# A first edge layer with 23 raw slots and 25 groups gathered ahead, its work buffers packed into a smaller area

### Which function is being tuned?

```python
h = jnp.maximum(_layernorm(x, axis=-1), 0.0)
# layer 0: rows h[dst] @ W.T, times edge_weight, are summed into the rows src
support = jnp.einsum('ni,oi->no', h, W)
x = x + jax.ops.segment_sum(support[dst] * edge_weight[:, None], src, num_segments=N)
h = jnp.maximum(_layernorm(x, axis=-1), 0.0)
# layer 1: rows h[src] are summed into the rows dst, then the MLP
agg = jax.ops.segment_sum(h[src], dst, num_segments=N)
h1 = (h + agg) @ W1 + b1
h1 = relu((h1 - mean(h1, 0)) * rsqrt(var(h1, 0) + 1e-5) * gamma + beta)
x = x + relu(h1 @ W2 + b2)
```

### Which lines change?

The ring of raw rows in layer 0 has 23 slots in place of 16, and 25 groups (100 gathers) are issued ahead of the first scatter in place of 15 (60 gathers). The 96 gathers that are left are spread over the same 45 turns, so most turns hold two gathers. The slots are paid for in SBUF: the second half of `arena_r` is cut down to what the later stages use, layer 0's summed rows and weighed rows move into the first half, and three small node tensors move into `arena`. As the turns of a 23-slot ring can't be looped over 49 groups, ScalarE's and VectorE's steps of layer 0 are written out. The number of gathers, scatters and all arithmetic stay.

```diff
-    RING = (16, 8)
-    LEAD = (15, 8)
+    RING = (23, 8)
+    LEAD = (25, 8)
...
-        node_rstd = sb("node_rstd", [P, CHUNKS, ROWS])
-        node_std = sb("node_std", [P, CHUNKS, ROWS])
-        node_shift = sb("node_shift", [P, CHUNKS, ROWS])
...
-        arena_r = sb("arena_r", [P, 2 * WEIGHTS_R], F32R)
+        ARENA_R = WEIGHTS_R + 2 * KB * CHUNK + 8 * CHUNK
+        arena_r = sb("arena_r", [P, ARENA_R], F32R)
...
-        sums_at = before_at + 2 * QUAD * P
+        assert before_at + 2 * QUAD * P <= ARENA_R
+        sums_at = 4 * SLOT
...
-        rows_hi = [carve(arena_r, at, QUAD, D)[0] for at in (sums_at + 2 * KB * QUAD * P, 0)]
-        rows_lo = [carve(arena_r, at, QUAD, D)[0] for at in (SLOT, 2 * SLOT)]
+        rows_hi = [carve(arena_r, at, QUAD, D)[0] for at in (0, SLOT)]
+        rows_lo = [carve(arena_r, at, QUAD, D)[0] for at in (2 * SLOT, 3 * SLOT)]
...
+        node_at = bn_at + KB * D
+        node_rstd, node_at = carve(arena, node_at, CHUNKS, ROWS)
+        node_std, node_at = carve(arena, node_at, CHUNKS, ROWS)
+        node_shift, node_at = carve(arena, node_at, CHUNKS, ROWS)
...
-                turns(act, GROUPS + 1, 1, 3, lambda t: edges(l, t), per=l.ring)
+                if l.n == 0:
+                    for t in range(GROUPS + 1):
+                        edges(l, Turn(0, 0, t))
+                else:
+                    turns(act, GROUPS + 1, 1, 3, lambda t: edges(l, t), per=l.ring)
...
-                passes = (GROUPS - first - (AHEAD + 2)) // l.ring
+                passes = (0, (GROUPS - first - (AHEAD + 2)) // l.ring)[l.n]
...
-                looped(passes, l.ring * (EDGE + NODE * l.n), edge_pass)
+                if passes:
+                    looped(passes, l.ring * (EDGE + NODE * l.n), edge_pass)
```

More of the change, by code:

```diff
@@ L140, in gnn_program @@
         same_before = [carve(arena_r, before_at + s * QUAD * P, QUAD, P)[0] for s in range(2)]
-        sums_at = before_at + 2 * QUAD * P
+        assert before_at + 2 * QUAD * P <= ARENA_R
+        sums_at = 4 * SLOT
         summed_hi, summed_lo = (carve(arena_r, sums_at + s * KB * QUAD * P, KB, QUAD * P)[0] for s in range(2))
-        assert sums_at + 2 * KB * QUAD * P + SLOT <= 2 * WEIGHTS_R and 3 * SLOT <= WEIGHTS_R
-        rows_hi = [carve(arena_r, at, QUAD, D)[0] for at in (sums_at + 2 * KB * QUAD * P, 0)]
-        rows_lo = [carve(arena_r, at, QUAD, D)[0] for at in (SLOT, 2 * SLOT)]
-        assert RING[1] <= 8 and RING[0] >= 16 and ROWS * D == SLOT
+        assert sums_at + 2 * KB * QUAD * P <= WEIGHTS_R
+        rows_hi = [carve(arena_r, at, QUAD, D)[0] for at in (0, SLOT)]
+        rows_lo = [carve(arena_r, at, QUAD, D)[0] for at in (2 * SLOT, 3 * SLOT)]
+        assert RING[1] <= 8 and RING[0] >= 22 and ROWS * D == SLOT
         agg_in = [carve(arena, s * SLOT, ROWS, D)[0] for s in range(LOADS)]
@@ L160, in gnn_program @@
         cov = [carve(arena, bn_at + k * D, D)[0] for k in range(KB)]
-        assert bn_at + KB * D <= SLOTS * SLOT
+        node_at = bn_at + KB * D
+        node_rstd, node_at = carve(arena, node_at, CHUNKS, ROWS)
+        node_std, node_at = carve(arena, node_at, CHUNKS, ROWS)
+        node_shift, node_at = carve(arena, node_at, CHUNKS, ROWS)
+        assert node_at <= RING[0] * SLOT
         w1_hi = carve(arena_r, 0, KB, HID)[0]
```

### What does the profiler show before the change?

How to read it: one execution, slowest core, us unless ns; L and a number is a source line. 1 busy time by engine, 2 the same in 40 slices (tenths; PEclk the granted TensorE clock), 3 DMA queues, 4 the chain that set the end, 5 groups by cost and what they waited for, 6 DMA issues and landing times.

```text
span 3989.1 us, 58593 instructions
## 1 busy us (share of the span) xinstructions
PE 3528.1 (88%) x17911; PEld 3007.3 (75%) x17911; DVE 2164.4 (54%) x5128; ACT 2165.5 (54%) x3631; POOL 1029.7 (26%) x801
## 2 busy tenths in 40 slices
PE   0477876688787689999999999999999999999999
PEld 0377776577666567778888888888888888888888
DVE  0466665476565578845555455455455555545544
ACT  0355554233322299946666656666666666665665
POOL 6288888688877700000000000000000000000000
PEclk9888888788888899999999999999999999999999
DMA  9977776577777799812212212211211221221220
GB/s 340 308 188 193 184 195 131 138 168 165 160 159 154 155 350 359 330 42 74 68 63 68 74 63 64 78 63 63 79 63 63 73 69 63 69 73 63 64 78 32
DMA packets 172581, 517.35 MB, mean 130 GB/s; under 512 B 26133, under 2 KB 78352, under 8 KB 166576
## 3 DMA queue, kind: packets, MB, share of 16 engines
q1 hardware_dynamic: 96160, 412.93, 30.0%
q0 software_dynamic: 75264, 102.81, 15.4%
q10 hardware_dynamic: 1072, 0.76, 0.1%
HBM read 361.58 MB, written 206.03 MB: 142 GB/s over the span
## 4 chain that ended last, share of the span: by engine, by line
PE 59%; POOL 19%; issue 9%; DMA 7%; ACT 5%; DVE 1%; ACTq 0%; POOLq 0%; SPq 0%; DVEq 0%
PE ps_a L1208 27%; PE ps_b L1222 18%; PE ps_b L1223 9%; POOL x_table L496 7%; POOL agg_table L496 6%; POOL arena L486 6%; DMA x_table<-in_x 4%; ACT arena L625 4%; PE ps_a L1192 2%; DMA agg_table<-arena,scatter_now 1%; DMA x_table<-arena,scatter_now 1%; ACT arena_r L643 1%; PE ps_b L1119 0%; DMA arena<-x_table,gather_ids 0%; PE ps_b L1108 0%
## 5 line engine op out<-in xcount | busy, mean ns | idle before, releaser
L1208 PE MATMUL ps_a<-arena_r 128*128 128x512 f32 (+1 forms) x4704 | 1198.3, 393 | 1.5 <-DVE arena_r L1031 1.5
L1222 PE MATMUL ps_b<-arena_r 128*128 128x512 f32 x3128 | 1138.1, 399 | 0.1
L1039 DVE TENSOR_TENSOR arena_r<-arena,arena_r 128x512 fp32r<-128x512 f32 (+1 forms) x784 | 540.2, 689 | 960.4 <-ACT arena_r L682 960.4
L677 ACT ACTIVATE arena<-ps_a,bn_bias,bn_scale 128x512 f32<-128x512 f32 (+1 forms) x784 | 607.2, 774 | 779.8 <-PE ps_a L1208 779.6
L1208 PEld LDWEIGHTS ps_a<-arena_r 128*128 128x128 f32 x4704 | 835.8, 188 | 178.7 <-ACT arena_r L668 1.9
L1223 PE MATMUL ps_b<-arena_r 128*128 128x256 f32 x3128 | 875.5, 280 | 0.0
L1222 PEld LDWEIGHTS ps_b<-arena_r 128*128 128x128 f32 x3128 | 587.8, 188 | 132.5 <-issue 0.4
L1223 PEld LDWEIGHTS ps_b<-arena_r 128*128 128x128 f32 x3128 | 590.5, 189 | 26.8
L682 ACT ACTIVATE arena_r<-arena 128x512 fp32r<-128x512 f32 (+1 forms) x784 | 495.0, 631 | 71.8 <-ACT arena L677 0.4
L1119 PE MATMUL ps_b<-arena,arena_r 128*128 128x256 f32 x1568 | 410.6, 428 | 0.0
L625 ACT ACTIVATE arena<-arena,norm_now 128x256 f32<-128x256 f32 (+1 forms) x782 | 405.2, 595 | 3.5 <-DVE norm_now L930 3.5
(11 more groups left out here) (116 smaller groups left out, 3879.2 us busy)
## 6 DMA issues: line engine op xcount, KB each, us to landing
arena<-x_table SPq DMA_DIRECT2D x291, 512.0 KB, 3.7
arena<-agg_table SPq DMA_DIRECT2D x194, 512.0 KB, 5.2
x_table<-in_x SPq DMA_DIRECT2D x10, 5000.0 KB, 32.5
agg_table<-zeros SPq DMA_DIRECT2D x40, 1250.0 KB, 5.3
out<-zeros SPq DMA_DIRECT2D x97, 512.0 KB, 6.0
arena<-in_x,gather_ids POOLq DMA_INDIRECT x196, 5.1
x_table<-arena,scatter_now POOLq DMA_INDIRECT x196, 4.0
arena<-x_table,gather_ids POOLq DMA_INDIRECT x196, 2.9
```

The source lines that it names most:

```text
L677: act.activation(hid[m % 2][:, 0:w], ps_a[:, 2 + m % 2, 0:w], ACT.Relu, scale=bn_scale[:, m:m + 1], bias=bn_bias[:, m:m + 1]).then_inc(hid ...
L1039: dve.tensor_tensor(hid_lo[m % 4][:, 0:w], hid[m % 2][:, 0:w], hid_hi[m % 4][:, 0:w].bitcast(F32), ALU.subtract).then_inc(hid_lo_ready, 1)
L1208: ins = pe.matmul(ps_a[:, 2 + m % 2, 0:w], w_part[:, kb, cols], h_part[:, kb, 0:w], start=(t == 0), stop=(t == len(terms) - 1))
L1222: pe.matmul(ps_b[0:p, r, :], hid_hi[m % 4][:, cols], w2, start=(m == 0), stop=(m == MB - 1), skip_group_check=True)
```

### How fast was the old version?

| | |
|---|---|
| time, median of 3 runs | 3991.4 us (3989.78 to 3992.15) |
| time of the profiled execution | 3991.25 us |
| its span | 3989.1 us |
| granted TensorE clock, mean | 0.946 |
| TensorE matmul busy | 3528.1 us, 88% |
| VectorE, ScalarE busy | 2164.4 us, 2165.5 us (54% each) |
| GpSimd busy | 1029.7 us, 26% |
| chain that ended last: PE, POOL, issue, DMA, ACT | 59%, 19%, 9%, 7%, 5% |

### What did the forecast say?

GpSimd's instruction stream was taken to bound layer 0 after the copy. From 3991.4 us, minus 51 for 40 gathers, plus 5 beside the copy and 3 for landings, gives 3948 us; predicted 3949 us, range 3934 to 3968 us.

### Faster or slower?

The edit saved 0.58% of the run time.

| | before | after |
|---|---|---|
| time, median | 3991.78 us (3989.78 to 3995.0, 4 runs) | 3967.12 us (3966.72 to 3970.04, 4 runs) |
| ratio, 95% interval | | 0.9942 [0.9931, 0.9954] |
| span of the profiled execution | 3989.1 us | 3965.0 us |
| first scatter of layer 0 starts | 170.50 us | 170.54 us |
| second turn of scatters starts | 186.58 us | 201.76 us |

The change is faster by 0.58%, some 23 us by the ratio; 42 us were forecast. Layer 0 holds nearly all of it: 22.5 us of the 24.1 us between the two spans lie between the first scatter of layer 0 and the first gather of layer 1.

What follows compares the result with a forecast made beforehand.

Steps and rivals of the forecast that it cites:

- 5 us allowed for the gathers beside the copy: Copy of x: 40 more gathers share its DMA engines, so layer 0's first scatter starts an estimated 5 us later.
- 36 gathers fewer at 1.28 us: Turns of layer 0: each gather moved out saves 0.978 us plus a 0.30 us gap; 40 give back 51 us.
- 3 us allowed for landings: Layer 0's turns: the wait for a turn's last scatter to land comes nearer and costs 3 us over the layer.
- GpSimd's own stream: Layer 0 after the copy: GpSimd's four scatters and about three gathers a turn bound it; arithmetic follows.
- move into idle time: Before 170 us: GpSimd idles 75.3 us behind the copy, and 40 more gathers at 1.28 us fit there.
- the legs of the copy: Copy of x: first two legs took 34.45 and 37.53 us, the last 32.34; 7.3 us for some 60 gathers.
- the landing at 4.29 us: End of a turn: last scatter lands 4.29 us after issue began; its issue, two gathers and gaps fill 4.5 us.
- New places and written-out steps: Layer 0: the buffers' new places and the written-out steps should cost nothing.
- The way to end slower that the prediction named: Layer 0: turn stays 11.6 us through landing or TensorE's loop, copy ends 15 us later; about 4006 us; slower: 0.04.

### Why was the prediction right in direction and wrong in size?

A turn is four scatters, the gathers that follow them, and a wait until the scatters have landed. The main cause of the 23 us: turns 2 to 42 of layer 0 became 31.4 us shorter with 36 gathers fewer in them, and the 40 gathers issued earlier put 15.1 us of backlog in front of the second turn. Both were forecast better, and each makes about half of the shortfall:

| stretch of layer 0 | forecast | measured |
|---|---|---|
| the end of the copy and the first turn: 5 us allowed for the gathers beside the copy, one gather fewer | +5 - 1.3 = +3.7 us | +15.1 us |
| turns 2 to 42, 36 gathers fewer at 1.28 us, 3 us allowed for landings | -46 + 3 = -43 us | -31.4 us |
| the last turns, three gathers fewer | -3.8 us | -6.2 us |
| sum | -43 us | -22.5 us, of 24.1 us between the spans |

**What bounds.** GpSimd's own stream was said to bound layer 0, with arithmetic behind it. That holds: after the change ScalarE still waits 4.6 us a turn for a landing, and the turns fell from 11.63 us to 10.73 us once they held two gathers in place of three.

**The gathers were said to move into idle time for an estimated 5 us. This step failed.** GpSimd was idle for 75.3 us behind the copy, but the DMA engines were not. The rows of busy time by stretch say so, in the columns DMA share and GB/s, of the kernel after (before it read 0.98 and 336 up to 170 us):

```profile
0.00:170.00 170.00, 35.89 (x204) 31.04 (x204) 33.29 (x115) 28.52 (x57) 102.92 (x117) 0.99 0.98 335
170.00:200.00 30.00, 0.00 (x0) 0.00 (x0) 4.11 (x14) 0.00 (x0) 8.52 (x6) 0.50 1.04 333
```

40 gathers are 5.2 MB, and at the 333 to 335 GB/s of these rows that is 15.7 us. The first turn grew by 15.1 us, from 16.1 to 31.2 us. With 20 groups ahead it took 23.7 us and with 15 again 16.2 us. The prediction read the cost off the legs of the copy, of which the first two were 7.3 us longer than if they had been like the last, and put that down to 60 gathers. But by 80 us only 1.6 MB, the bytes of 12 gathers, had moved on GpSimd's queue: a packet of the copy was 20 times as large as one of the gathers, and the DMA engines sent as many of one as of the other. With 60 gathers ahead some 30 were still waiting when the copy ended, and with 100 some 70, so the 40 more didn't move the copy's end at all (first scatter at 170.50 us before, at 170.54 us after). The cost stood behind it, as a backlog on the queue that the first scatters use too. The Trainium skill says in "DMA: Bandwidth & Descriptors", Queues, rings and completion order, that a DMA engine goes round its queues packet by packet; the trace agrees (228 packets against 231 from 40 to 80 us). What a packet holds was 55 KB for contiguous pieces and 1 KB for strided rows.

That being served earlier doesn't make the gathers free was shown by a copy in interleaved 1 KB rows: each gather then landed after 6.1 us and no backlog was left, but the copy ended 18 us later, and the second turn started at 198.63 us in place of 201.76 us. In that form the copy gave up only 46 GB/s to gathers that got 99, by an estimate 0.18 us for each gather and not 0.38. So the price of 15 us is that of the contiguous copy, where the kernels with 20 and with 15 groups ahead bear it out; that the second turn came within 3 us of the same place is partly luck.

**Each gather taken out of the turns was said to give back 1.28 us. It gave 0.87 us; this step failed too, for as much.** Turns 2 to 42 lost 36 gathers and 31.4 us, where 1.28 us each would be 46. Two things took the rest. A turn can't get shorter than its landing: from the start of its last scatter to the next turn's first takes 4.70 us with no gather, and in the mean 5.91 us with three and 4.82 us with two, so the third gather bought 1.09 us, and further ones would buy little. The prediction had put the landing at 4.29 us from the chain, and left out the 0.8 us between a landing and the next scatter (3.83 us of landing and 4.70 us in all, in the turn with no gather).

And the part from the first scatter of a turn to its last grew by 0.19 us, from 5.73 to 5.92 us. That is the third scatter, which took 1.77 us in the mean in place of 1.57. It is stretched where it starts while VectorE runs an instruction with two inputs in SBUF, and so is a gather. The whole timeline of a turn after the change:

```profile
464.09 1.67 DVE L795 SCALAR_TENSOR_TENSOR arena_r<-arena,info_now,arena_r 128x256 fp32r<-128x256 f32 x4
...
465.34 1.85 POOL L499 DMA_INDIRECT x_table<-arena,scatter_now  x1 [0.30 <-issue]
...
469.07 0.66 DVE L787 TENSOR_TENSOR arena_r<-arena_r,before 128x512 fp32r<-128x512 f32 x1
469.36 1.26 POOL L489 DMA_INDIRECT arena<-in_x,gather_ids  x1 [0.30 <-issue]
```

Before, the turns are longer and the same VectorE instructions are over when the scatter and the gather start:

```profile
467.52 1.67 DVE L788 SCALAR_TENSOR_TENSOR arena_r<-arena,info_now,arena_r 128x256 fp32r<-128x256 f32 x4
...
469.77 1.56 POOL L496 DMA_INDIRECT x_table<-arena,scatter_now  x1 [0.30 <-issue]
...
472.62 0.65 DVE L780 TENSOR_TENSOR arena_r<-arena_r,before 128x512 fp32r<-128x512 f32 x1
473.67 1.02 POOL L486 DMA_INDIRECT arena<-in_x,gather_ids  x1 [0.30 <-issue]
```

With VectorE's masking product (line 787 above) run twice, the gather kept its 1.26 us and the kernel its time (3967.8 us), since the second product ran after the gather's start. With the four comparisons run twice, gathers started during a comparison or during the masking product, took 1.19 us in the mean in place of 1.09 us, and the kernel took 3975.4 us. So it is what VectorE runs when GpSimd starts a transfer that stretches it, and not all that runs beside it. (Before, it was the fourth scatter that started during the comparisons, 1.72 us in the mean against 1.58 after; what that one gained fell into the part that the landing bounds.) The Trainium skill, "SBUF — State Buffer", Who interferes with whom, says that a tensor_scalar can enter a mode that takes the port pair shared with GpSimd, and that a VectorE instruction with two SBUF inputs contends with a GpSimd instruction that reads SBUF. The traces agree: gathers took 1.20 to 1.25 us when started during a comparison, which is a tensor_scalar, and 1.25 to 1.29 us during the masking product, which has two SBUF inputs; scatters started during VectorE's product with one input in PSUM kept 1.58 to 1.62 us.

**The wait for landings was allowed 3 us.** Idle time before a scatter rose from 0.300 to 0.331 us, which is 5.0 us over the 160 scatters of turns 3 to 42. Right in kind.

**New places and written-out steps were said to cost nothing.** Right: with 15 groups ahead and all the rest of the change the ratio was 0.9994 [0.9985, 1.0004].

**Left out of the sum:** the last turns shrank from 83.3 to 77.1 us, by 2.4 us more than their three gathers were put at. VectorE waited there for late gathers five times, 36.4 us in all, and after the change three times, 25.8 us (640 to 720 us).

The way to end slower that the prediction named had both effects in it. It put 15 us on the end of the copy; the 15 us came, but behind the copy, whose end stood still. And it made the landing the limit of a turn: that came too, but at 10.2 to 10.3 us, which the turns with no gather take, and not at 11.6 us, so that most of the gain in the turns stayed.

### What carries over to other kernels?

Before moving transfers into an engine's idle time, look at the DMA share of that same stretch: if it is near 1, the transfers cost their bytes there, here 0.38 us for each 128 KB beside a contiguous copy, and what is won is only the issue time that they no longer take later. Such a cost needn't show where it arises; look for it behind the big transfer, in the first landing on the queue that piled up. Ask also whether the queue of the moved transfers already has a backlog there: a bigger one then leaves the big transfer's end where it was. And a loop that waits for a landing has a floor (here 4.7 us from the issue of the last scatter): count the work that still covers it, since what goes below it buys nothing. Shorter turns also shift the engines against each other, here the third scatter into a VectorE instruction that stretches it.

### What did the runs show of the hardware?

- Beside a contiguous copy the DMA engines sent as many packets of GpSimd's queue as of the copy's, but of 2.6 KB against 55 KB; gathers landed 110 us after their issue. With the copy in strided rows of 1 KB they landed after 6.1 us, and copy and gathers together ran at 378 GB/s (15.13 MB in 40 us) in place of 333. The copy alone in such rows ran at 321 GB/s.
- Cutting a contiguous copy into other row lengths (2,500 parts or 5,000) left its packets at 55 KB.
- Accumulating scatters took from 1.55 us of GpSimd, and gathers from 0.94 us; beside VectorE up to 1.87 us and 1.37 us, with 0.30 us between any two.
- What counted was VectorE's instruction at the transfer's start and how much of it was left: gathers took 1.34 to 1.37 us with some 0.5 us of the masking product left, 1.25 to 1.29 us with 0.35 to 0.40 us, and 0.99 to 1.00 us with 0.13 to 0.14 us. A second masking product that ran once the gather had started added nothing. Of 37 scatters started during a comparison, the 6 with 0.31 to 0.36 us of it left took 1.73 to 1.78 us, and the 31 that started when it had just begun 1.55 to 1.57 us.
